# One reduce for the feed-forward maximum, and an order with a place for every item, in a fused tokenizer, attention and feed-forward kernel

**Trace summary.** The page is one execution under the profiler, slowest core; times in us unless marked ns, Lnnn a source line. Parts: engine busy times, 40 slices in busy tenths (PEclk is TensorE's granted clock), DMA queues, the critical chain, the costliest instruction groups (busy, mean ns, idle before and its releaser), DMA issues.

```text
span 452.9 us, 8288 instructions
## 1 busy us (share of the span) xinstructions
PE 373.4 (82%) x2920; PEld 283.7 (63%) x2920; DVE 328.4 (73%) x644; ACT 260.2 (57%) x507; POOL 205.6 (45%) x244
## 2 busy tenths in 40 slices
PE   1797999979898989899999999898988789646324
PEld 1465676757756876777677668765875578426203
DVE  1357148663999699869978997897688556985972
ACT  2233267566866785787578747774785155603501
POOL 3335463897069528951993297449600430000000
PEclk9998999996999999999999999999998559955856
DMA  7670140000001000110000000000300001000101
GB/s 234 139 164 22 49 164 11 10 15 1 2 9 27 3 2 11 41 47 1 16 9 2 1 17 8 1 6 19 93 1 0 1 1 31 2 0 3 27 0 30
DMA packets 17787, 13.85 MB, mean 31 GB/s; under 512 B 10109, under 2 KB 16698, under 8 KB 17747
## 3 DMA queue, kind: packets, MB, share of 16 engines
q1 hardware_dynamic: 16852, 12.18, 10.4%
q10 hardware_dynamic: 895, 1.16, 1.0%
HBM read 7.91 MB, written 2.70 MB: 23 GB/s over the span
## 4 chain that ended last, share of the span: by engine, by line
PE 62%; DVE 15%; ACT 10%; issue 6%; POOL 4%; DMA 2%; ACTq 0%; DVEq 0%; POOLq 0%
PE bank L1472 8%; PE bank L1404 6%; PE bank L1560 6%; PE bank L1486 5%; PE bank L1454 5%; PE bank L1513 4%; PE bank L1539 4%; PE bank L1353 4%; ACT shared L983 3%; PE bank L1451 3%; PE bank L1540 3%; PE bank L1462 3%; PE bank L1504 3%; DVE shared L1219 2%; DVE shared L1222 2%
## 5 line engine op out<-in xcount | busy, mean ns | idle before, releaser
L932 ACT COPY pT<-bank 94x480 f32<-94x480 f32 x88 | 48.8, 554 | 47.8 <-PE bank L1472 47.1
L1143 DVE TENSOR_REDUCE mx<-bank 120x4 fp32r<-120x376 f32 x88 | 47.5, 545 | 39.2 <-PE bank L1454 39.1
L777 POOL TENSOR_TENSOR rs<-ve,half_neg 110x3 f32<-110x3 f32 x16 | 15.8, 988 | 95.8 <-DVE ve L1171 60.5
L1472 PE MATMUL bank<-cst,pr 120*94 120x120 f32 x352 | 53.9, 277 | 6.4 <-ACT pT L932 3.6
L1454 PE MATMUL bank<-kbd,q_hl 128*120 128x376 f32 x176 | 57.6, 419 | 0.0
L924 ACT ACTIVATE pr<-bank 120x376 f32<-120x376 f32 x88 | 42.5, 487 | 20.7 <-PE bank L1462 19.5
L799 POOL TENSOR_TENSOR rc<-qk,cst 110x320 f32<-110x320 f32 x22 | 19.9, 904 | 75.7 <-ACT qk L900 74.5
L968 ACT ACTIVATE shared<-bank,conv 128x330 f32<-128x330 f32 x64 | 40.3, 632 | 15.7 <-PE bank L1540 15.5
L1472 PEld LDWEIGHTS bank<-cst,pr 120*94 120x94 f32 x352 | 38.6, 129 | 17.0 <-issue 7.8
L1539 PE MATMUL bank<-xT_hi,w1T 128*128 128x330 f32 x128 | 44.5, 353 | 5.0 <-DVE shared L1222 4.9
L1486 PE MATMUL bank<-pT,vw 94*32 94x120 f32 x704 | 36.7, 296 | 3.9 <-ACT pT L932 3.7
(11 more groups left out here) (117 smaller groups left out, 838.2 us busy)
## 6 DMA issues: line engine op xcount, KB each, us to landing
out<-h SPq DMA_DIRECT2D x8, 330.0 KB
wn<-in_w SPq DMA_DIRECT2D x2, 1024.0 KB, 6.9
shared<-in_x SPq DMA_DIRECT2D x4, 432.0 KB
vw<-qk SPq DMA_DIRECT2D x40, 23.5 KB
h<-in_txt SPq DMA_DIRECT2D x1, 770.0 KB
wlT<-in_lin SPq DMA_DIRECT2D x1, 768.0 KB, 7.2
h<-tokp SPq DMA_DIRECT2D x14, 36.0 KB
h<-in_txt SPq DMA_DIRECT2D x1, 448.0 KB
```

The source lines that it names most:

```text
L932: nc.scalar.copy(pT[:, g % 3, :], PT_BANK[0:KW, 0:HKV * QP]).then_inc(p_kept, 1)
L1143: nc.vector.tensor_reduce(mx[:, g % 4, :].bitcast(F32R), S_BANKS[g % 2][0:QP, 0:HKV * KW].rearrange("p (k c) -> p k c", k=HKV), axis=AX.X, ...
L1472: o = nc.tensor.transpose(PT_BANK[0:KW, kv * QP:(kv + 1) * QP], pr[:, g % 3, kv * KW:(kv + 1) * KW], ident[0:QP, 0:QP])
```

**Starting point.**

| | before |
|---|---|
| median of three runs | 457.4 us (455.94 to 457.56) |
| the profiled execution's own time | 455.02 us |
| its span, first to last instruction | 452.9 us |
| mean granted TensorE clock | 0.911 |
| busy: PE / DVE / ACT / POOL | 373.4 / 328.4 / 260.2 / 205.6 us |

**Computes.**

```python
# tokens: class token, 36 patches of 16x16x3 projected to 256, 128 text rows
h = concat([cls, patches @ W_lin.T + b_lin], 1) + position_embeddings
h = concat([h, txt], 1)                                   # [16, 165, 256]
# attention on layernorm(h): 16 query heads, 4 key/value heads of 16, rope,
# mask |i - j| <= 32, softmax, output projection
h = h + attention(layernorm(h))
# feed-forward on x = layernorm(h)
def act_quant(x):
    scale = 127.0 / clip(max(abs(x), axis=-1), 1e-5)
    return clip(round(x * scale), -128, 127) / scale
u = act_quant(x) @ ternary(w1).T                          # hidden 1024
u = silu(depthwise_conv3(u) + conv_b)                     # along the sequence
h = h + act_quant(u) @ ternary(w2).T                      # needs max |u| per token
```

**Change tried.** Two things change. First, `max_g` is one step per pair and not two: it waits for both halves of silu and reduces all eight channel tiles at once. The tile gm has one row of T and not three, the join and its semaphore go.

```diff
-        gm, at = carve(shared, at, 128, [3, T])
+        gm, at = carve(shared, at, 128, [T])
...
-            def max_g(n, p):
-                ms = slice(HALFC * p, HALFC * (p + 1))
-                dve.wait_ge(silued, NP * n + p + 1)
-                if n and p == 0:
+            def max_g(n):
+                dve.wait_ge(silued, NP * (n + 1))
+                if n:
                     dve.wait_ge(max_turned, n)
-                nc.vector.tensor_reduce(gm[:, p, :], u[:, ms, :].rearrange("p m t -> p t m"), axis=AX.X,
-                                        op=ALU.max, apply_absolute_value=True).then_inc(part_maxed, 1)
-                if p:
-                    dve.wait_ge(part_maxed, NP * (n + 1))
-                    nc.vector.tensor_tensor(gm[:, 2, :], gm[:, 0, :], gm[:, 1, :], ALU.max).then_inc(g_maxed, 1)
+                nc.vector.tensor_reduce(gm[:, :], u[:, :, :].rearrange("p m t -> p t m"), axis=AX.X,
+                                        op=ALU.max, apply_absolute_value=True).then_inc(g_maxed, 1)
...
-                    o = nc.tensor.transpose(xs_bank(n, 0)[0:TT, t * 128:(t + 1) * 128], gm[:, 2, t * TT:(t + 1) * TT], ident)
+                    o = nc.tensor.transpose(xs_bank(n, 0)[0:TT, t * 128:(t + 1) * 128], gm[:, t * TT:(t + 1) * TT], ident)
```

Second, the table is replaced. A step now has a place in its engine's queue for each pair, so every pair has an order of its own, and each engine is ordered anew:

```diff
-    usual, single = ORDER[name]
-    return [(STEP * n + t, (n, k)) for n in range(PAIRS) for k, t in enumerate(single.get(n, usual)) if t is not None]
+    return [(t, (n, k)) for n in range(PAIRS) for k, t in enumerate(ORDER[name][n]) if t is not None]
...
+    'dve.max_g': (
+        (74,), (112,), (150,), (186,), (224,), (263,), (297,), (318,),
+    ),
```

More of the change, by code:

```diff
@@ new lines @@
+    'pe.turn_k': (
+        (13, 16),
+        (60, 66),
+        (126, 133),
+        (194, 212),
+        (275, 284),
+        (346, 367),
+        (439, 445),
+        (508, 521),
+    ),
+    'pe.scores': (
[8 rows of a table added]
+    ),
+    'pe.shift': (
[8 rows of a table added]
+    ),
+    'pe.turn_p': (
[8 rows of a table added]
+    ),
+    'pe.context': (
[8 rows of a table added]
+    ),
+    'pe.turn_ctx': (
+        (49, 67, 92),
+        (114, 136, 165),
+        (195, 215, 243),
+        (267, 290, 319),
+        (344, 369, 397),
+        (420, 444, 473),
+        (499, 522, 546),
+        (566, 589, 606),
+    ),
@@ new lines @@
+    'pe.up': (
[8 rows of a table added]
+    ),
+    'pe.turn_max': (
+        (180,),
+        (256,),
+        (332,),
+        (405,),
+        (483,),
+        (562,),
+        (610,),
+        (624,),
+    ),
+    'pe.spread': (
+        (186,),
+        (263,),
+        (338,),
+        (413,),
+        (490,),
+        (567,),
+        (611,),
+        (625,),
+    ),
+    'pe.down': (
+        (197, 200, 201),
+        (277, 278, 279),
+        (350, 352, 353),
+        (426, 427, 429),
+        (503, 506, 507),
+        (577, 578, 579),
+        (612, 614, 615),
+        (626, 627, 628),
+    ),
@@ new lines @@
+    'dve.stats1': (
+        (4,),
+        (9,),
+        (14,),
+        (32,),
+        (53,),
+        (90,),
+        (128,),
+        (165,),
+    ),
+    'dve.norm1': (
+        (6,),
+        (),
+        (),
+        (),
+        (),
+        (),
+        (),
+        (),
+    ),
+    'dve.rope': (
+        (None, 10, 11),
+        (),
+        (),
+        (),
+        (),
+        (),
+        (),
+        (),
+    ),
+    'dve.keep_k': (
+        (None, 12),
+        (),
+        (),
+        (),
+        (),
+        (),
+        (),
+        (),
+    ),
@@ new lines @@
+    'dve.max_x': (
+        (50,),
+        (83,),
+        (122,),
+        (159,),
+        (197,),
+        (234,),
+        (272,),
+        (300,),
+    ),
+    'dve.low_x': (
+        (55,),
+        (91,),
+        (130,),
+        (167,),
+        (204,),
+        (241,),
+        (279,),
+        (305,),
+    ),
+    'dve.taps': (
[8 rows of a table added]
+    ),
+    'dve.silu': (
+        (64, 73),
+        (106, 111),
+        (140, 149),
+        (179, 185),
+        (216, 222),
+        (256, 262),
+        (289, 296),
+        (315, 317),
+    ),
@@ new lines @@
+    'dve.add_ffn': (
+        (87, 88, 89),
+        (125, 126, 127),
+        (161, 162, 164),
+        (199, 202, 203),
+        (236, 237, 239),
+        (275, 277, 278),
+        (304, 306, 307),
+        (322, 323, 324),
+    ),
+    'dve.norm2': (
+        (),
+        (),
+        (),
+        (),
+        (),
+        (),
+        (),
+        (298,),
+    ),
+    'dve.quant_x': (
+        (),
+        (),
+        (),
+        (),
+        (),
+        (),
+        (),
+        (303,),
+    ),
@@ new lines @@
+    'act.quant_x': (
+        (86,),
+        (135,),
+        (188,),
+        (238,),
+        (291,),
+        (343,),
+        (389,),
+        (),
+    ),
+    'act.high_x': (
+        (92,),
+        (142,),
+        (195,),
+        (245,),
+        (297,),
+        (349,),
+        (394,),
+        (416,),
+    ),
+    'act.mid': (
[8 rows of a table added]
+    ),
+    'act.tanh': (
+        (105, 116),
+        (159, 168),
+        (208, 220),
+        (261, 270),
+        (312, 322),
+        (367, 374),
+        (406, 413),
+        (424, 426),
+    ),
@@ new lines @@
+    'act.conv_g': (
+        (133, 134),
+        (184, 187),
+        (236, 237),
+        (287, 288),
+        (338, 340),
+        (387, 388),
+        (414, 415),
+        (427, 428),
+    ),
+    'pool.rstd1': (
+        (1,),
+        (2,),
+        (8,),
+        (10,),
+        (18,),
+        (26,),
+        (34,),
+        (42,),
+    ),
+    'pool.rope': (
+        (3, None, None),
+        (5, 6, 7),
+        (11, 12, 13),
+        (20, 21, 22),
+        (27, 28, 29),
+        (36, 37, 38),
+        (43, 44, 45),
+        (50, 51, 52),
+    ),
@@ new lines @@
+    'pool.norm1': (
+        (),
+        (4,),
+        (9,),
+        (16,),
+        (19,),
+        (32,),
+        (35,),
+        (49,),
+    ),
+    'pool.rstd2': (
+        (14,),
+        (23,),
+        (30,),
+        (39,),
+        (46,),
+        (53,),
+        (56,),
+        (59,),
+    ),
+    'pool.norm2': (
+        (15,),
+        (24,),
+        (31,),
+        (40,),
+        (47,),
+        (54,),
+        (57,),
+        (),
+    ),
+    'pool.dequant_x': (
+        (17,),
+        (25,),
+        (33,),
+        (41,),
+        (48,),
+        (55,),
+        (58,),
+        (),
+    ),
```

517 lines of the change are left out of this document (222 added, 295 removed), and 120 rows, old and new, of the table ORDER.

**Forecast.** TensorE, busy 82% of the span, was taken as the bound, losing time standing still and at a lower clock. Terms -2.7 - 4.5 - 3.9 - 3.5 - 1.3 + 0.9 = -15.0 us from 457.4 gave 442 us, range 431 to 454.

**After the run.** Faster: a run takes 4.9% less time than it did.

The changed kernel takes 434.14 us (median of ten executions, 430.62 to 436.69) against 455.96 us (454.85 to 457.58) for the kernel before beside it on the chip: a ratio of 0.951, with an interval of 0.948 to 0.955. In later series the kernel before took about 446 us in some executions (mean granted clock 0.932 to 0.936) and 449 to 460 us in most (0.904 to 0.925; the profiled one has 0.911), and against the quickest ones, 445.61 to 451.92 us, the changed kernel's ratio is 0.974 (0.968 to 0.979).

The account below looks back on a forecast made before the run.

Parts of the forecast that it names:

- the deeper gain: Rival: both falls of the clock go and half the middle's idle time, -32.8 us to 425 us; chance 0.17.
- start: Before attention: statistics ahead of both rope tiles end PE's wait for the third rope tile, -2.7 us, other bound 0.
- the stop near 100 us: At 99 us: PE's 2.40 us stall and the lower clock to 110 us go, -4.5 us, bounds -5.75 and 0.
- middle: 110 to 345 us: attention waits fall by 6.4 us, waits for the reduce add 2.5, sum -3.9 us.
- 345 to 373 us: Stop for a probability copy and the lower clock behind it partly go, -3.5 us, bounds 0 and -15.2.
- the drain: Last two pairs: +0.3 reduce, -1.0 earlier scale, -1.4 max_x under the spread, +0.8 later last up; sum -1.3 us.
- the end: Last pair: the whole reduce follows the second silu, so turn_max comes later, +0.9 us.
- The bound "0": At the kernel's beginning: the least gain given for moving the statistics, 0 us, since the first DMAs still rule.
- 29 of 42 tight links: Attention blocks, pairs 1 to 5: links with at most two PE steps between fall from 42 to 13, for -6.4 us.
- I expect a wait at turn_max instead: Pair 5, 345 to 373 us: fewer PE steps under its reduce and a later second tanh, so only -3.5 us taken.
- the slower rival: PE stops at turn_max for the reduce and the clock falls, 5.75 us per such pair, 461 to 479 us; chance 0.08.
- The reduce: VectorE, each pair: one strided reduce of 2640 elements takes 4.7 us, between 2.9 and 4.9, for 5.40 before.

Follow-up runs that it names:

- the second execution: The changed kernel run and profiled again, nothing altered, in a later series: median 435.05 us, span 430.0 us.
- three contiguous steps: Changed kernel with the strided reduce replaced by three contiguous maxima, absolute value left out: 440.41 us.

**Why the prediction was right in its total, and where it was not.**

442 us was forecast, in 431 to 454, and 434.1 us came out: faster, inside the range, half way to the deeper gain (425 us). The medians differ by 21.8 us. The traces differ by 16.8 us, and those can be divided, at the starts of `turn_max` before and after (137.44 and 137.85 us in pair 0, 311.63 and 304.62 in pair 4, 400.72 and 385.55 in pair 6, 435.48 and 418.10 in pair 7). After the change PE has by then done six short steps more in pair 0 (about 2.3 us by their rows) and two fewer in pair 4 (1.3 us); this is taken out. The last column has PE's idle time in the stretch, before and after:

| stretch | forecast | measured | idle |
|---|---|---|---|
| start and the stop near 100 us, to pair 0 | -2.7 - 4.5 = -7.2 | +0.4 - 2.3 = -1.9 | 22.2, 22.8 |
| middle, pair 0 to pair 4 | -3.9 | -7.0 + 1.3 + 1.9 = -3.8 | 12.3, 12.3 |
| 345 to 373 us and the drain up to `turn_max`, pair 4 to pair 6 | -3.5 + 0.3 + 0.8 = -2.4 | -15.2 + 5.7 = -9.5 | 14.2, 14.0 |
| the rest of the drain, and the end to the last `turn_max` | -2.4 + 0.9 = -1.5 | -17.4 + 15.2 = -2.2 | 20.4, 19.1 |
| behind it | 0 | +0.6 | 10.5, 10.5 |

That the total is inside the range is luck in part: the first stretch gave 5.3 us less than forecast and the third 7.1 us more.

**The start failed.** "Now the statistics stand ahead of both, where VectorE waited 3.62 us for qk" took that wait as room. The statistics wait for another thing, the DMA of the tokens, until 34.77 us, and all rope tiles wait with them, GpSimd's by way of the scale. PE waits 4.03 us for the rope instead of 2.71 (2.29 us in the second execution). The bound "0" was no bound: a step moved ahead of a wait brings its own wait. Turning the move back gave about 2 us, between chips.

**The stop near 100 us.** It went and the clock there is 1.00, as said. In the first profile 76 to 84 us took back 1.4 us by the clock and as much by standing still; the second had nothing of it. Moving `max_x` alone, to the one place that was tried, moved the stop to ScalarE's queue.

**The middle** came out at its size, but by luck, since its mechanism failed. The forecast took the time out of PE's waits. The two stretches, before and after:

```profile
137.44:311.63 174.19, 161.87 (x1399) 126.13 (x1396) 148.69 (x297) 123.90 (x244) 109.97 (x131) 1.00 0.05 13
137.85:304.62 166.77, 154.48 (x1368) 122.50 (x1367) 142.16 (x275) 120.74 (x241) 102.61 (x122) 1.00 0.07 16
```

PE's idle time is 12.3 us in both, at the full clock in both. The busy time fell by 7.4 us, of which 3.6 us are the steps that lie elsewhere; the other 3.8 us are the same steps in less busy time, and why they take less is not shown. From 110 to 345 us the attention's waits did fall, by 5.3 us (6.4 said, from 29 of 42 tight links, which is nearer two of three than the "three of four" of the text). "Nearly all come from the attention blocks" overlooked the 4.1 us of `up`, which went as well. Against both stand VectorE's 8.5 us. `turn_max` waits for the reduce in four pairs, 25.5 - 12.3 - 7.6 = 5.6 us in all, where 2.5 was said, and the shifts and the scale wait beside it.

**345 to 373 us** was mis-sized: -2.4 said with the drain's part, -9.5 measured. The stretches from pair 4 to pair 6:

```profile
311.63:400.72 89.09, 74.90 (x592) 57.28 (x589) 66.49 (x122) 51.43 (x96) 20.04 (x21) 0.84 0.06 18
304.62:385.55 80.93, 66.89 (x601) 51.94 (x601) 68.14 (x132) 50.53 (x96) 20.80 (x21) 0.95 0.05 13
```

The clock gives 74.90 x 0.16 - 66.89 x 0.05 = 8.6 us of it, and idle time next to nothing. "I expect a wait at turn_max instead" came true, 1.8 us at 347.58 us, but it did not cost the clock. This is also why the slower rival failed, although its stops came in four pairs: the clock fell after one of them (304 to 312 us, 1.5 us). Both took from the earlier trace rows that a stop of 2 us brings the low clock with it, and the same stop at 349.27 us with a clock of 0.95 behind it shows that it need not. How much of the 8.6 us the new order brought, and how much this one execution of the kernel before, is open.

**The reduce** takes 4.77 us, 4.7 said. The price goes with the strided elements, 1.81 ns each for 2640 as 1.84 ns for 1320, and not with the outputs, 330 in both. The Trainium skill's "SBUF — State Buffer" (Specifications) has a penalty for each crossing to a new 16-byte line, by which the prediction came to about 4.9 us, and the trace agrees. **The drain** came as said in its steps (the scale 0.97 us behind the reduce, `max_x` under the spread). Its last part is in one row of the table with **the end**, where +0.83 us was measured from tanh to `turn_max` for +0.9; the row is 0.7 us better than forecast, which the runs don't divide further.

**What the sum missed as a whole** is its kind. It was put together of waits for the greater part, and PE's idle time fell by only 0.8 us (3.8 us in the second execution); 16.0 us are busy time of the same matmuls, of which the clock accounts for 10 to 11 us. A count of waits would not have found this; the clock by stretch finds the larger part.

**What to carry to other kernels.**

Split the span into busy and idle time of TensorE first: where the same matmuls are busy longer, look at the granted clock by stretch, and take as the clock's loss only busy time times the missing clock. A wait removed is worth most where a lower clock goes with it. A step moved takes its own waits along, so ask what it waits for itself, and behind which queue the old wait reappears; three of the moves here only changed the place of a wait. Where one engine is the path, as VectorE in the last two pairs, shorten its work; the same cut in the busy middle cost more than it gave.

**What was not expected of the hardware.**

The same three contiguous steps take 2.88 us in the last pair and 3.42 us in the mean over all pairs, where GpSimd works beside VectorE. GpSimd's rope step grew too, from a mean of 664 ns with the reduce to 788 ns. The Trainium skill's "SBUF — State Buffer" (SBUF: two separate sides) says that a VectorE operation with two inputs in SBUF and a GpSimd operation that reads SBUF shut each other out of a shared pair of ports; by that rule both should lengthen, and the trace agrees.

The clock after a stop of the same length, in the same place of the program, was 0.63 over 32 us in one kernel and 0.95 in another that differs by one step 245 us earlier. Whether that step or the execution made the difference is open: one of each was traced, and the unchanged program varies by 12 us from one execution to another.
